# Routed expert stage: sorted rows with place and gate, results scattered to token order, products turned; and a top-64 search over two halves

### What does this kernel compute?

```python
# L0 feed-forward, 8 experts of 256 -> 1024 -> 256, the best two of each token
g = softmax(h @ Wr); top2_w, top2_idx = top_k(g, 2); top2_w /= sum(top2_w)
expert_out = relu(h @ W1[e]) @ W2[e]
out = sum(expert_out[top2_idx] * top2_w)
x = layernorm(x + out)
# L1 attention, 16 heads, 512 + 16 keys
dots = einsum('bhij,hk->bkij', dots, pre_proj)          # causal mask after it
vk = top_k(dots, 64)[0][..., -1:]
attn = softmax(where(dots < vk, neg, dots))
# L1 cross stage: taps of a diagonal state-space filter, K = 2 Re(dC . exp(dtA l)), and their spectrum
```

### What does the change do?

Sorted rows are 258 wide: the 257th value is the row's place in token order (plus 2048 for a token's second expert), the 258th its gate; rows without a token get a place past the end. The scatter to the sorted buffer runs first for the first expert of all tokens, then place and gate are changed and it runs for the second. In the experts, the hidden product is turned: W1's chunk of 128 columns is the stationary operand and the tile's turned rows move, so hidden values come out with features on partitions and need no transposes; VectorE copies the expert's W1 to a fixed place first. ScalarE scales results by the gate, GpSimd scatters each tile to token order. The products of the taps are made in the expert stage, a chunk every fourth tile. Combining and norm are one stage that goes by batch, with plain transfers in place of the gathers. In the attention, tiles of 344 keys or more are searched as two halves: elementwise maxima and minima of two halves, eight rounds over the maxima, four over the minima, and a merge of the two lists.

```diff
@@ l0_sort @@
-                for t in range(TT):
-                    for n in range(TOP0):
-                        pool.indirect_dma_start(G.sorted_x, ..., G.x[:, t, :], None).then_inc(G.scattered, 16)
+                for n in range(TOP0):
+                    for t in range(TT):
+                        if n:
+                            pool.wait_ge(second, t // NT + 1)
+                        pool.indirect_dma_start(G.sorted_x, ..., G.packed[:, t, :], None).then_inc(...)
...
                 K.coefficients_dve(dve)
+                for b in range(B):
+                    r = slice(b * NT, (b + 1) * NT)
+                    dve.wait_ge(G.scattered[b], 16 * NT)
+                    dve.tensor_scalar(G.packed[:, r, D], G.packed[:, r, D], float(TT * P), None, ALU.add)
+                    dve.tensor_copy(G.packed[:, r, D + 1], R.gates[:, 1, r]).then_inc(second, 1)
@@ l0_experts, sync @@
                 second(0)
+                with nc.allow_non_contiguous_dma(reason="place and gate of each sorted row"):
+                    sp.dma_start(meta[:], G.sorted_x.rearrange("(j p) w -> p j w", p=P)[:, :, D:ROW]).then_inc(meta_in, 16)
                 rows(2)
                 second(1)
...
-                    store(j)
+            @block.gpsimd
+            def _(pool):
+                pool.wait_ge(placed, 1)
+                for j in range(SLOTS):
+                    pool.wait_ge(y_done, j + 1)
+                    pool.indirect_dma_start(G.token_y, bass.IndirectOffsetOnAxis(ap=place[:, j:j + 1], axis=0),
+                                            ys[:, j % 3, :], None).then_inc(y_stored[j % 3], 16)
@@ l0_experts, tensor @@
-                        for k in range(KD):
-                            w = R.w1[:, bass.ds(e, 1), k, half * 512:half * 512 + 512].rearrange("p a f -> p (a f)")
-                            ins = pe.matmul(ph[half][:], xsT[:, j % 2, k, :], w, start=(k == 0), stop=(k == KD - 1))
+                        pe.wait_ge(w1_brought, 2 * j + half + 1)
+                        for f in range(HF):
+                            for k in range(KD):
+                                ins = pe.matmul(ph[half][:, f * P:(f + 1) * P], first[half][:, k, f * P:(f + 1) * P], xsT[:, j % 2, k, :],
+                                                start=(k == 0), stop=(k == KD - 1))
...
+                def taps(c):
+                    pe.wait_ge(K.dve_steps, made + K.STEPS * (c + 1))
+                    if c >= 1:
+                        pe.wait_ge(taps_read, c)
+                    for i in range(CW):
+                        ins = pe.matmul(pk[:, i, :], K.V[:, CW * c + i, :], K.U[:, CW * c + i, :], start=True, stop=True)
+                    ins.then_inc(tapped, 1)
...
                 for j in range(SLOTS):
-                    turn_hidden(j)
                     if j + 1 < SLOTS:
                         hidden(j + 1)
                     out(j)
+                    if j % K.PIECES == 1 and 1 <= j // K.PIECES <= CHUNKS:
+                        taps(j // K.PIECES - 1)
@@ l0_experts, vector @@
+                def bring(j):
+                    e = dve.value_load(R.expert[0:1, j:j + 1], min_val=0, max_val=E0 - 1)
+                    for half in range(2):
+                        if j >= 1:
+                            dve.wait_ge(h_full, 2 * (j - 1) + half + 1)
+                        w = R.w1[:, bass.ds(e, 1), :, half * 512:half * 512 + 512].rearrange("p a k f -> p (a k) f")
+                        dve.tensor_copy(first[half], w).then_inc(w1_brought, 1)
...
+                    if j + 1 < SLOTS:
+                        bring(j + 1)
+                    if j == 0:
+                        dve.wait_ge(meta_in, 16)
+                        dve.tensor_copy(place[:], meta[:, :, 0]).then_inc(placed, 1)
@@ l0_combine -> l0_combine_and_norm, vector @@
+                for b in range(B):
+                    for n in range(TOP0):
+                        dve.wait_ge(fetched[b][n], 16)
+                        step(dve.tensor_tensor(G.x[:, rr, :], G.x[:, rr, :], y[:, n, rr, :], ALU.add))
+                    # bn_stats, bn_aggr, root, reciprocal and scaling of the batch's four tiles
@@ l1_attention, vector @@
+                        x, y = mixed[:, g % DEEP, 0:h], mixed[:, g % DEEP, h:wd]
+                        last[a, 0] = signal(dve.tensor_tensor(rest[:, a, 0:h], x, y, ALU.max))
+                        last[a, 1] = signal(dve.tensor_tensor(rest[:, a, h:wd], x, y, ALU.min))
+                    for q in range(LAST + 1):
+                        # match_replace (q > 0) and max on the maxima, and for q < 4 on the minima
...
+                        last[a, 0] = signal(dve.tensor_tensor(both[:, a], top[:, TOP1 // 2 - 1:TOP1][:, ::-1], low[:, a],
+                                                              ALU.min))
...
+                        dve.tensor_reduce(best[:, a, LAST, 7:8], both[:, a], AX.X, ALU.max).then_inc(found, 1)
...
+                    if halved(2 * pair):
+                        search_halves(pair, lanes)
+                        continue
```

More of the change, by code:

```diff
@@ L19 @@
 KD = D // P
+ROW = D + 2
 EPS = 1e-5
@@ L37, in __init__ @@
         self.ctxT = ctx.enter_context(nc.sbuf_tensor("ctxT", [PC, 2, B * C], F32))
-        self.scattered = ctx.enter_context(nc.semaphore("scattered"))
-        self.fetched = [ctx.enter_context(nc.semaphore(f"fetched{b}")) for b in range(B)]
+        self.scattered = [ctx.enter_context(nc.semaphore(f"scattered{i}")) for i in range(B + 1)]
+        self.returned = [ctx.enter_context(nc.semaphore(f"returned{i}")) for i in range(3)]
 def buffers(nc, ctx, tag):
@@ L1029 @@
     PIECES = 4
+    STEPS = 7
     def piece(self, dve, c, k):
@@ L1088, in l0_route @@
         wr = sb("wr", [P, KD, E0])
+        rows = sb("rows", [P, TT])
         below = sb("below", [P, E0, E0])
@@ L1116, in _ @@
             def _(sp):
+                sp.dma_start(rows[:], d["c_rows"]).then_inc(loaded, 16)
                 sp.dma_start(wr[:], d["L0_ffn_Wr"].rearrange("(k p) n -> p k n", p=P)).then_inc(loaded, 16)
@@ L1231, in l0_ffn @@
         K = ConvolutionKernel(nc, G, outer)
+        K.taps = sb("taps", [P, NT, D])
         l0_route(nc, G, R, K)
@@ L1409, in _ @@
             def _(dve):
-                for j in range(SLOTS):
[L1411 to L1415, removed]
+                def bring(j):
[5 more added lines that the diff above has]
+                        dve.tensor_copy(first[half], w).then_inc(w1_brought, 1)
+                dve.wait_ge(R.w1_loaded, 16 * E0)
+                bring(0)
+                for j in range(SLOTS):
+                    if j + 1 < SLOTS:
+                        bring(j + 1)
+                    if j == 0:
+                        dve.wait_ge(meta_in, 16)
+                        dve.tensor_copy(place[:], meta[:, :, 0]).then_inc(placed, 1)
+                    c = j // K.PIECES - 1
+                    if j % K.PIECES == 2 and 0 <= c < CHUNKS:
+                        dve.wait_ge(tapped, c + 1)
+                        for a in range(4):
+                            ins = dve.tensor_copy(K.taps[32 * a:32 * a + 32, :, CW * c:CW * c + CW],
+                                                  pk[:, :, :].rearrange("l c (j a) -> l a j c", a=4)[:, a])
+                        ins.then_inc(taps_read, 1)
                     if j // K.PIECES < CHUNKS:
@@ L2027, in after, with search_halves @@
                     dve.wait_ge(dve_steps, step)
+                def search_halves(pair, lanes):
+                    last = {}
+                    if searches(2 * pair):
+                        dve.wait_ge(found, searches(2 * pair))
+                    for a, g, wd in lanes:
+                        dve.wait_ge(cut_done, g + 1)
+                        if g >= 2:
+                            dve.wait_ge(neg_ready, g - 1)
+                        h = wd // 2
+                        x, y = mixed[:, g % DEEP, 0:h], mixed[:, g % DEEP, h:wd]
+                        last[a, 0] = signal(dve.tensor_tensor(rest[:, a, 0:h], x, y, ALU.max))
+                        last[a, 1] = signal(dve.tensor_tensor(rest[:, a, h:wd], x, y, ALU.min))
+                    for q in range(LAST + 1):
+                        for a, g, wd in lanes:
+                            h = wd // 2
+                            for part in range(2 if 2 * q <= LAST else 1):
+                                values = rest[:, a, part * h:part * h + h]
+                                if q:
+                                    top = best[:, a, q - 1, :] if part == 0 else low[:, a, 8 * q - 7:8 * q + 1]
+                                    after(last[a, part])
+                                    last[a, part] = signal(dve.match_replace(values, top, values, GONE))
+                        for a, g, wd in lanes:
+                            h = wd // 2
+                            for part in range(2 if 2 * q <= LAST else 1):
+                                values = rest[:, a, part * h:part * h + h]
```

(117 more changed lines are left out.)

103 lines of the change are left out of this document (54 added, 49 removed).

### What did one profiled run look like?

How to read it: one execution, slowest core, us unless ns; L and a number is a source line. 1 busy time by engine, 2 the same in 40 slices (tenths; PEclk the granted TensorE clock), 3 DMA queues, 4 the chain that set the end, 5 groups by cost and what they waited for, 6 DMA issues and landing times. The chain is left out here.

```text
span 3644.3 us, 41335 instructions
## 1 busy us (share of the span) xinstructions
PE 2827.2 (78%) x12008; PEld 1888.4 (52%) x12008; DVE 2408.5 (66%) x7594; ACT 1112.2 (31%) x2880; POOL 994.9 (27%) x1245
## 2 busy tenths in 40 slices
PE   4754897299977757875787678755479989999999
PEld 2322564167664345643564446434346756666666
DVE  4995564455440999899989998999857625212112
ACT  1112563144313333433343334332232123222221
POOL 2551000300030445444544454445423210000000
PEclk7555997699976778687868686876678999999999
DMA  2000001455533211221122112111020041212212
GB/s 92 0 0 16 6 1 40 151 168 165 164 106 102 87 56 55 72 77 56 53 73 77 56 53 74 61 57 36 5 79 1 1 99 60 74 52 70 72 52 67
DMA packets 180764, 235.39 MB, mean 65 GB/s; under 512 B 35761, under 2 KB 138869, under 8 KB 180286
## 3 DMA queue, kind: packets, MB, share of 16 engines
q1 hardware_dynamic: 177470, 224.37, 19.0%
q0 software_dynamic: 3072, 8.39, 0.7%
HBM read 170.57 MB, written 62.13 MB: 64 GB/s over the span
## 5 line engine op out<-in xcount | busy, mean ns | idle before, releaser
L2063 DVE MATCH_REPLACE8 a_rest<-a_best,a_rest 128x416 f32<-128x416 f32 (+54 forms) x1308 | 604.2, 469 | 0.0
L2071 DVE MAX8 a_best<-a_rest 128x8 f32<-128x416 f32 (+54 forms) x1308 | 565.6, 474 | 0.0
L1746 PE MATMUL a_pat<-a_kp,a_probs 128*128 128x128 f32 x1344 | 297.0, 396 | 205.9 <-POOL a_kp L1965 200.8
L1746 PEld LDWEIGHTS a_pat<-a_kp,a_probs 128*128 128x128 f32 x1344 | 263.6, 292 | 286.9 <-POOL a_kp L1965 262.3
L2004 POOL TENSOR_SCALAR a_probs<-a_mixed,a_best 128x120 f32<-128x120 f32 (+12 forms) x208 | 285.7, 1373 | 331.0 <-DVE a_best L2075 304.8
L1727 PE MATMUL a_psc<-a_kT,branch 64*128 64x264 f32 (+3 forms) x640 | 228.1, 615 | 153.9 <-ACT a_stage L1829 153.4
L3133 DVE TENSOR_TENSOR tl_hT<-tl_act_out,tl_gate 128x512 f32<-128x512 f32 x128 | 88.6, 692 | 385.8 <-ACT tl_act_out L3001 385.7
L1737 PE MATMUL a_pmix<-a_rows,a_kpre 128*128 128x264 f32 (+41 forms) x528 | 185.3, 481 | 84.3 <-ACT a_mixed L1862 79.6
L1727 PEld LDWEIGHTS a_psc<-a_kT,branch 64*128 64x128 f32 x640 | 119.7, 262 | 244.8 <-ACT a_stage L1829 219.3
L2915 PE MATMUL tl_py<-tl_w,tl_hT 128*128 128x256 f32 x1024 | 241.6, 379 | 0.0
L2896 PE MATMUL tl_ph<-xT,tl_w 128*128 128x512 f32 x512 | 240.7, 592 | 0.0
(11 more groups left out here) (419 smaller groups left out, 5331.7 us busy)
## 6 DMA issues: line engine op xcount, KB each, us to landing
f_w<-in_L_ffn_W SPq DMA_DIRECT2D x39, 1024.0 KB, 5.5
tl_gate<-l_gates SPq DMA_DIRECT2D x256, 128.0 KB, 2.9
l_scores<-a_stage SPq DMA_DIRECT2D x32, 528.0 KB, 2.7
l_scores<-a_stage SPq DMA_DIRECT2D x32, 400.0 KB, 2.4
l_scores<-a_stage SPq DMA_DIRECT2D x32, 272.0 KB, 2.1
f0o_w<-in_L_ffn_W SPq DMA_DIRECT2D x8, 1024.0 KB, 12.6
sorted_x<-z_blank SPq DMA_DIRECT2D x1, 4992.0 KB, 15.6
f_xs<-sorted_x SPq DMA_DIRECT2D x39, 128.0 KB, 5.1
```

What stands on the lines that cost most here:

```text
L1746: ins = pe.matmul(pat[:, at + c, :], probs[:, g % 4, c * P:(c + 1) * P], kp[:, g % 4, :], start=True, stop=True)
L2063: last[a] = signal(dve.match_replace(rest[:, a, 0:wd], best[:, a, q - 1, :], rows_of[a] if q == 1 else rest[:, a, 0:wd], GONE))
L2071: last[a] = signal(dve.max(best[:, a, q, :], rest[:, a, 0:wd]))
```

### How long did it take before?

| | before |
|---|---|
| time, median of 3 runs | 3639.1 us (3638.81 to 3639.38) |
| time of the profiled execution | 3646.16 us |
| its span | 3644.3 us |
| PE busy | 2827.2 us (78%) |
| DVE busy | 2408.5 us (66%) |
| ACT busy | 1112.2 us (31%) |
| POOL busy | 994.9 us (27%) |
| L2063 MATCH_REPLACE8, busy | 604.2 us |
| L2071 MAX8, busy | 565.6 us |
| L1337 hidden products of the experts, busy | 143.1 us |
| L1357 output products of the experts, busy | 141.1 us |

### Did it help?

New time over old: 1.0073, so slower.

| | before | after |
|---|---|---|
| time, median of 10 runs each | 3643.32 us (3638.81 to 3650.24) | 3675.64 us (3649.43 to 3677.43) |
| ratio of the mean times | | 1.0073, 95% interval 1.0054 to 1.0092 |
| span of the profiled execution | 3644.3 us | 3671.9 us |

What follows compares the result with a forecast made beforehand. Bounds: a never idle TensorE in the expert stage, a serial tail, VectorE's search in the attention. Experts with start 6 us less, tail 32 us, search 15 us: 53 us less, so 3586 us, range 3560 to 3615 us.

Steps and rivals of the forecast that it cites:

- 6 us less were forecast: Expert stage: net of transposes gone, taps' products moved in and start costs, 6 us less.
- the eight transposes, 0.87 us, go; that is 39 x 0.87 = 34 us less: Expert stage, TensorE: each tile loses eight transposes of 0.87 us, 34 us less over 39 tiles.
- about 3.5 us, the same as before: Expert stage: the turned hidden product, 32 records of 128 columns, takes about 3.5 us at full clock, unchanged.
- The way to the slower side: Expert stage: VectorE's W1 copies don't fit between hidden products, 94 us more, 3680 us; slower by over 0.2% had chance 0.06.
- 22 us at full clock: Expert stage: the taps' products, 26.7 us before behind an idle stretch, add an estimated 22 us there.
- the 6 us put at the start: Start: the transfer of 4,992 eight-byte pieces and the split scatter cost about 6 us.
- 72 us to 40 us: Tail, taps' start to the attention's first transfer: 72 us becomes an estimated 40 us, 32 us less.
- 15 us less: Attention, VectorE's search over halves: about 15 us less over 48 pairs.
- as forecast (0.7 us): Attention search, widest pair: 19.6 us to 16.9 us, about 2 us given back, some 0.7 us gained.
- forecast at nothing: Attention search, pairs near 344 keys: halving gains nothing.

### Why was the prediction wrong?

The forecast was 3586 us (3560 to 3615), the measured time 3675.6 us, on the other side of the kernel before.

**The main cause.** The expert stage takes 39.3 us more (356.8 us for 317.5 us) where 6 us less were forecast. It is not that the new work is too much, but that TensorE waits for two other engines, and that its clock fell behind some of these waits. With rows turned and copied one product earlier and the exponential and sine one tile earlier, and no operation added or taken away, the stage took 304.6 us and the kernel 3625.1 us, 0.9952 of the kernel before.

**The step that failed first: "the eight transposes, 0.87 us, go; that is 39 x 0.87 = 34 us less".** They went, but they had covered something. Between a tile's output product and the next hidden product ScalarE has to bring out a result (a copy of 0.37 us, now a scaling by the gate of 0.47 us) and copy the turned rows (0.37 us). The old order had the transposes of the hidden values there, which need neither. Without them the way from the turned rows to TensorE's next product is 0.99 us for 0.22 us, about 0.77 us a tile and 28 to 30 us in all. TensorE's idle time was nearly none before the change, and from that I took every piece of its work for a piece of time; whether the next product could start sooner was not asked. With the rows alone turned and copied earlier, plain tiles fell to 7.24 to 7.35 us, near the 7.1 us that the forecast amounts to.

**The turned product costs "about 3.5 us, the same as before".** Right to a few per cent, though the row it was taken from gives more: sixteen records (eight products) in 3.78 us at half the clock are thirty-two in 3.78 us at full clock. Where nothing is waited for it takes 3.57 us from its start to the next product's, for 3.44 us. In the changed kernel it took 3.68 us, so 0.24 us a tile or 9 us. The Trainium skill, in "TensorE: Matmul & The Clock Gate", section "LDWEIGHTS (loading the stationary operand)", gives a load's time as its columns over 1.2, an estimate of 107 ns for 128 columns. Here 3.57 us over 32 records are 112 ns, load and product together, near that estimate. Output products of 256 columns took 216 ns a record, 108 ns for 128 columns, so in the trace loads and products overlap and don't add.

**The way to the slower side was named, with the wrong size and a chance of 0.06.** The prediction said that VectorE's copies of W1 might not fit because it is in a piece of the taps' factors, 2.4 us on each of 39 tiles. It happens on every fourth tile, eight in all: 9.37 us for 8.12 us, 1.25 us each, 10 us together. The reason is not the amount of work. VectorE stands 6.24 us waiting for a sine that ScalarE has queued behind a result; with the exponential and the sine one tile earlier, and the rest of the changed order kept, the stage took 21.3 us less and every tile without taps 8.12 us. Each engine's sum of work per tile was looked at; the order in which one queue has it was not.

**Not foreseen: the clock.** Seven hidden products of the profiled execution lasted 5.4 us for 3.8 us, because the granted clock was 0.50 (1.2 GHz) in them for 1.00 (2.4 GHz). That is 1.6 us each, 11 us in all. TensorE had stood 1.86 us before six of them, waiting for the copy of W1, and 0.46 us before the seventh. With the rows and the sine both earlier, or the sine alone, the waits for the copy were gone and no product was slow in this way. The waits alone don't decide it, though: with the filling transfer moved to behind the first weights the same eight waits stood there, the clock did not fall, and the stage took 344.4 us for 356.8 us.

**The taps' products, "22 us at full clock".** They took 10.25 - 8.12 = 2.13 us on eight tiles, 17 us. That part went better than forecast. So did the 6 us put at the start for the transfer of places and gates and the split scatter: from the first attention's first product to the first turned rows of the stage the kernel took 1.0 us more.

The parts make up the stage: -34 (transposes) + 28 (ScalarE's wait) + 9 (turned product) + 10 (W1's copies) + 11 (clock) + 17 (taps) = 41 us, for 39.3 us measured.

**The tail, "72 us to 40 us".** The direction was right and the size half: from the last output product to the attention's first transfer it fell from 74.4 to 58.4 us, 16 us and not 32. The 40 us had no room for the 7 us between the last product and the new stage's first transfer, and they let the transforms start early. The transform's table, whose load formerly ran beneath the taps, now lands 11 us into the stage (the taps' products no longer cover it), and the first batch's norm waits 13.2 us for ScalarE. This is read from the trace; no run moved it.

**The search over halves, "15 us less".** Put into the kernel before by itself, it gave a ratio of 0.9996 (0.9986 to 1.0006), so hardly more than nothing. From the attention's first transfer to the end it took 4.6 us less so, and 7.2 us less in the changed kernel, but this stretch differs by 15 us between profiles of kernels that all have the new search. The widest pair gained 0.64 us, as forecast (0.7 us). The pair of 344 keys, forecast at nothing, lost 0.30 us: splitting and merging cost more there than the saved width. The gain starts only at about 400 keys (0.27 us lost at 376, 0.12 us gained at 408), where the forecast had it at nothing near 344 and rising from there; by the lengths of the 48 pairs the search itself takes about 5 us less, a third of the forecast.

**Not foreseen: the start.** The first product comes 10.5 us later, as the fill of 4,992 pieces of 8 bytes is ahead of the first weights on the same queue. The prediction's sum has no term for the first weights' wait. Moved behind the weights it gave back 5.9 us; the other 4.6 us stayed. The Trainium skill, in "DMA: Bandwidth & Descriptors", section "Specifications", gives at least 512 bytes for a transfer at full rate, with read-modify-write below it. The trace agrees that small pieces are dear for their size: these 39 KB landed about 6 us after the 4,992 KB that were issued ahead of them (18.82 + 24.9 against 17.55 + 20.3 us). That a read-modify-write is behind it no run here shows.

**What stays open.** The changed kernel varies from 3649 to 3677 us. The falls of the clock in the expert stage account for 12.4 us between two profiles with the same order in it, and the attention's stretch differs by up to 15 us between profiles with the same search. The run of 3649.4 us had a mean granted clock of 0.826, those of 3672 us and more 0.812 to 0.818, so the spread goes with the clock. What decides whether it falls behind a given wait was not tried.

### What carries over to other kernels?

Before crediting the removal of work from a busy engine, look at what the others do meanwhile: short work that depends on nothing may be all that covers a copy on another engine, and then it has to be replaced by other work in the order, here by the output product. When an engine takes on a step that the critical one waits for, such as a copy of weights, go through its queue in order, and see whether anything ahead of that step waits for a third engine. A wait of TensorE can cost more than its own length, so look at the granted clock behind it: here eight waits cost 10 us, and the slower clock of seven products another 11 us. A transfer of many small pieces belongs behind the loads that the first product needs.

### What did the runs show of the hardware that was not expected?

The issue of one transfer of 4,992 pieces of 8 bytes held SyncE's queue for 10.76 us where nothing was in front of it but the clearing transfer; issued behind the weights it was through in 0.38 us and landed 12.6 us later, for 24.9 us. Not all of that hold need be the small pieces': the load of the first weights, 768 KB, issued straight behind the clearing transfer, held the queue for 9.32 us before the change and for 11.36 us with the fill moved. Clearing the same 4,992 KB took 20.3 us at a row pitch of 1,032 bytes and 15.6 us at 1,024; the two kernels differ in more than that, so the pitch is a likely cause and not a shown one.

In one and the same order of operations TensorE's granted clock fell to 0.50 in seven hidden products of one execution and in none of another, six times right behind a wait of 1.86 us that both have. And 128-column float32 records, each with its own weight load, run at 112 ns where nothing is waited for, against 108 ns for half of a 256-column record (3.45 us for 16 records, 216 ns each).
